# A graph-attention kernel: seven of eight chunks have a slot fetched row by row, 56 rows by SyncE's queue and 72 by ScalarE's, into a buffer of four places

## The edit

The period of the loops over chunks becomes eight. Before, chunks with t mod 4 = 0 had no row-fetched slot, and now only chunks with t mod 8 = 0 have none, so GpSimd gathers 24 slots in one chunk of eight and 23 in the seven others, where it was 24 in one of four. Each row-fetched slot now belongs to one chunk's fetch work as a whole: SyncE's queue issues 56 rows, in two groups of 28, for the next chunk, and ScalarE's queue issues 72 rows for the chunk after the next, in groups of 22 and 22 ahead of the emptying of the sums, and 28 after it. In the one chunk of eight whose target has no such slot neither queue fetches rows. The buffer `own` has four places for three. The fetched slot is always the last of its chunk, and the lifted slot always the one before it. A 128x512 tile of the last stage, `mask4`, moves into the shared `arena`.

```diff
--- before.py
+++ after.py
@@ -28,10 +28,12 @@
 SLOTS = CHUNK + 1
 CUT = 16
 ROUND_OF = 4
-OWN_A_ROUND = 3
-HALF = 64
-A_STEP = OWN_A_ROUND * HALF // ROUND_OF
+PERIOD = 8
+BY_SP = 56
+BY_ACT = P - BY_SP
 AT_ONCE = 32
+SP_PARTS = ((0, 28), (28, 56))
+ACT_PARTS = ((0, 22), (22, 44), (44, 72))
 ARENA = 22604
 LIFT = CHUNK - 2
 SPAN = 7
...
@@ -344,37 +345,29 @@
                 return (0, CUT) if t == T - 1 else (CUT, CHUNK)
             return 0, CHUNK
 
-        def own_of(t, r):
-
-
-            if isinstance(t, int) and (t == 2 or t >= T - 1):
-                return None
-            return r - 1 if r else None
+        def has_own(t, r):
+
+
+            return r != 0 and not (isinstance(t, int) and (t < 1 or t >= T - 1))
+
+        def has_lift(t):
+
+
+            return not (isinstance(t, int) and (t < ROUND_OF - 1 or t >= T - 1))
+
+        def by_pool(t, r):
+
+
+            return [*range(LIFT), *([] if has_lift(t) else [LIFT]), *([] if has_own(t, r) else [CHUNK - 1])]
 
         def gathered(t, r, turn):
 
 
-            if r % 2:
-                return LIFT * (2 * turn + (r + 1) // 2) + 1
             if isinstance(t, int) and t == 0:
                 return CHUNK
-            both = LIFT + CHUNK - 1
-            return both * turn + (2 * CHUNK if r else 2 * CHUNK - LIFT + (1 if isinstance(t, int) and t == T - 1 else 0))
-
-        def has_lift(t):
-
-
-            return not (isinstance(t, int) and (t < ROUND_OF - 1 or t >= T - 1))
-
-        def lift_slot(r):
-
-
-            return LIFT if r else CHUNK - 1
-
-        def places(at, size):
-
-
-            return [((at + i) // HALF, (at + i) % HALF) for i in range(size)]
+            if r % 2:
+                return LIFT * (PERIOD // 2 * turn + (r + 1) // 2) + 1
+            return LIFT * (PERIOD // 2 * turn + r // 2) + CHUNK + 1 + turn + (2 if isinstance(t, int) and t == T - 1 else 0)
 
         def flat(ap):
             return ap.rearrange("p h s -> p (h s)")
@@ -446,11 +439,11 @@
                 return starts
 
             def fetch(start, j, run):
-                sp.dma_start(own_bytes[run:run + 1, j, :], table_bytes[None, bass.ds(start, ROW_BYTES)]).then_inc(own_in[j][run // HALF], 16)
+                sp.dma_start(own_bytes[run:run + 1, j, :], table_bytes[None, bass.ds(start, ROW_BYTES)]).then_inc(own_in[j][0 if run < BY_SP else 1], 16)
 
             def load_own(q):
-                sp.dma_start(own_sp[0:1, 0:OWN_A_ROUND * HALF].rearrange("p (j i) -> p j i", i=HALF),
-                             own_ids[None, bass.ds(q * OWN_A_ROUND, OWN_A_ROUND), 0:HALF]).then_inc(own_sp_in, 16)
+                sp.dma_start(own_sp[0:1, 0:ROUND_OF * BY_SP].rearrange("p (j i) -> p j i", i=BY_SP),
+                             own_ids[None, bass.ds(q * ROUND_OF, ROUND_OF), 0:BY_SP]).then_inc(own_sp_in, 16)
 
             def stage(i):
                 lo, hi, to = staged_rows[i]
...
@@ -498,34 +491,35 @@
 
             def load_chunk(t, b, before, r, turn):
                 at_least(sp, terms_ready, t - 1)
-                if r == ROUND_OF - 1 and not (isinstance(t, int) and t >= T - ROUND_OF):
-                    load_lift(turn + 1)
+                if r % ROUND_OF == ROUND_OF - 1 and not (isinstance(t, int) and t >= T - ROUND_OF):
+                    load_lift(PERIOD // ROUND_OF * turn + r // ROUND_OF + 1)
                 if not isinstance(t, int) or t >= 2:
                     load_ids(t, b)
                     load_feats(t, b)
                 sp.dma_start(seed_c[:, b, :, :], seeds_v[:, bass.ds(t * (CHUNK * H), CHUNK * H)].rearrange("p (c h) -> p c h", h=H)).then_inc(seed_in[b], 16)
 
-            def fetch_half(t, i, r, turn):
-                if isinstance(t, int) and not ROUND_OF <= t < T - 1:
+            def fetch_part(t, part, r, turn):
+                of = (r + 1) % PERIOD
+                if (isinstance(t, int) and not 2 <= t < T - 2) or not has_own(t + 1, of):
                     return
-                if r == 0 and i == 0:
-                    sp.wait_ge(own_sp_in, 16 * (turn + 1))
+                j, q = of % ROUND_OF, PERIOD // ROUND_OF * turn + (r + 1) // ROUND_OF
+                if part == SP_PARTS[0] and (of in (1, ROUND_OF) or isinstance(t, int) and t == 2):
+                    sp.wait_ge(own_sp_in, 16 * (q + 2))
                     sp.sem_inc(queue_past, 1)
-                at = r * A_STEP + i * (A_STEP // 2)
-                starts = pick(at, A_STEP // 2)
-                if at + A_STEP // 2 == OWN_A_ROUND * HALF and not (isinstance(t, int) and t == T - 2):
-                    load_own(turn + 1)
-                for start, (j, run) in zip(starts, places(at, A_STEP // 2)):
-                    fetch(start, j, run)
+                starts = pick(j * BY_SP + part[0], part[1] - part[0])
+                if j == ROUND_OF - 1 and part == SP_PARTS[-1] and not (isinstance(t, int) and t == T - 3):
+                    load_own(q + 1)
+                for run, start in enumerate(starts):
+                    fetch(start, j, part[0] + run)
 
             def load_fetch_store(t, b, before, r, turn):
                 load_chunk(t, b, before, r, turn)
-                fetch_half(t, 0, r, turn)
+                fetch_part(t, SP_PARTS[0], r, turn)
                 if not (isinstance(t, int) and t < 2):
                     store_running(t - 2)
-                fetch_half(t, 1, r, turn)
-
-            fourwise(sp, T, load_fetch_store, after=3)
+                fetch_part(t, SP_PARTS[1], r, turn)
+
+            roundwise(sp, T, load_fetch_store, after=3)
             for t in range(T - 2, STEPS):
                 store_running(t)
 
@@ -599,7 +593,7 @@
                 pool.wait_ge(src_in[b], 16 * (before + 1))
                 pool.sem_inc(pool_past, 1)
                 last = isinstance(t, int) and t == T - 1
-                for c in range(CUT if last else lift_slot(r) if has_lift(t) else CHUNK if own_of(t, r) is None else CHUNK - 1):
+                for c in range(CUT) if last else by_pool(t, r):
                     gather(rows[:, b, c, :], table, src_c[:, b, c:c + 1]).then_inc(rows_in[b], 16)
                 if last:
                     for c in range(CUT, CHUNK):
...
@@ -775,11 +769,11 @@
                 return starts
 
             def fetch(start, j, run):
-                act.dma_start(own_bytes[run:run + 1, j, :], table_bytes[None, bass.ds(start, ROW_BYTES)]).then_inc(own_in[j][run // HALF], 16)
+                act.dma_start(own_bytes[run:run + 1, j, :], table_bytes[None, bass.ds(start, ROW_BYTES)]).then_inc(own_in[j][0 if run < BY_SP else 1], 16)
 
             def load_own(q):
-                act.dma_start(own_act[0:1, :].rearrange("p (j i) -> p j i", i=HALF),
-                              own_ids[None, bass.ds(q * OWN_A_ROUND, OWN_A_ROUND), HALF:P]).then_inc(own_act_in, 16)
+                act.dma_start(own_act[0:1, :].rearrange("p (j i) -> p j i", i=BY_ACT),
+                              own_ids[None, bass.ds(q * ROUND_OF, ROUND_OF), BY_SP:P]).then_inc(own_act_in, 16)
 
             def exps(t, b):
                 lo, hi = slots_of(t)
@@ -803,32 +797,33 @@
                 act.activation(dump[:, 0:hi - lo, 0:W].rearrange("p c (h w) -> p h w c", h=H), narrow4(sums[:, :, :, :], slots)[:, :, :, 1:slots], ACT.Copy)
                 act.activation(dump[:, 0:hi - lo, W:RW].rearrange("p c h -> p h c"), narrow(top[:, b, :, :], slots)[:, :, 1:slots], ACT.Copy).then_inc(dump_ready, 1)
 
-            def fetch_half(t, i, r, turn):
-                if isinstance(t, int) and not 2 <= t <= T - 4:
+            def fetch_part(t, part, r, turn):
+                of = (r + 2) % PERIOD
+                if (isinstance(t, int) and not 1 <= t <= T - 4) or not has_own(t + 2, of):
                     return
-                step, q = (r + 2) % ROUND_OF, turn + (r + 2) // ROUND_OF
-                if step == 0 and i == 0:
-                    act.wait_ge(own_act_in, 16 * q)
+                j, q = of % ROUND_OF, PERIOD // ROUND_OF * turn + (r + 2) // ROUND_OF
+                if part == ACT_PARTS[0] and (of in (1, ROUND_OF) or isinstance(t, int) and t == 1):
+                    act.wait_ge(own_act_in, 16 * (q + 1))
                     act.sem_inc(queue_past, 1)
-                at = step * A_STEP + i * (A_STEP // 2)
-                starts = pick(at, A_STEP // 2)
-                if at + A_STEP // 2 == OWN_A_ROUND * HALF and not (isinstance(t, int) and t == T - 4):
+                starts = pick(j * BY_ACT + part[0], part[1] - part[0])
+                if j == ROUND_OF - 1 and part == ACT_PARTS[-1] and not (isinstance(t, int) and t == T - 4):
                     load_own(q + 1)
-                for start, (j, run) in zip(starts, places(at, A_STEP // 2)):
-                    fetch(start, j, HALF + run)
+                for run, start in enumerate(starts):
+                    fetch(start, j, BY_SP + part[0] + run)
 
             def weigh_fetch_empty(t, b, before, r, turn):
                 exps(t, b)
                 widen(t, b)
```

(75 more changed lines are left out.)

## The computation

```python
h = (node_features @ W_node.T).reshape(num_nodes, H, HD)
e = (edge_features @ W_edge.T).reshape(num_edges, H, HD)
src, tgt = (edge_indices[0], edge_indices[1])
h_src = h[src]
h_tgt = h[tgt]
att_in = jnp.concatenate([h_src, h_tgt, e], axis=-1)
att = jnp.sum(att_in * a, axis=-1)
att = jnp.where(att > 0, att, 0.2 * att)
m = jnp.maximum(jax.ops.segment_max(att, tgt, num_segments=num_nodes), 0.0)
ex = jnp.exp(att - m[tgt])
...
denom = jax.ops.segment_sum(ex, tgt, num_segments=num_nodes) + (num_edges - deg)[:, None] * jnp.exp(-m)
w = ex / denom[tgt]
h_prime = jax.ops.segment_sum(w[:, :, None] * h_src, tgt, num_segments=num_nodes)
return h_prime.reshape(num_nodes, H * HD)
```

## Baseline

| | before |
|---|---|
| device time, median of 3 runs | 4084.4 us |
| the profiled execution: its own time / its span | 4086.06 us / 4084.3 us |
| GpSimd busy (its indirect DMAs) | 3050.7 us, 75% |
| TensorE matmul busy | 3084.3 us, 76% |
| VectorE busy | 3032.9 us, 74% |
| ScalarE busy | 1311.8 us, 32% |
| mean busy share of the 16 DMA engines, 1900 to 2148 us | 0.46 to 0.48 |
| row fetches issued, SyncE's queue / ScalarE's queue | 6016 / 5760 |

### Its profile

One profiled execution on the slowest core, in us unless ns is written; L12 is line 12 of the kernel. 1 busy time (PEld: TensorE's weight loads), 2 busy tenths in 40 slices (PEclk: granted clock), 3 DMA queues, 4 the chain that ended last, 5 costly groups with the idle time before them and its releaser, 6 DMA issues.

```text
span 4084.3 us, 65801 instructions
## 1 busy us (share of the span) xinstructions
PE 3084.3 (76%) x13984; PEld 1830.7 (45%) x13984; DVE 3032.9 (74%) x4216; ACT 1311.8 (32%) x927; POOL 3050.7 (75%) x3222
## 2 busy tenths in 40 slices
PE   4205888888888888889888878888888888888800
PEld 4203545444545454545444544454444444554400
DVE  7357787877787878777878787878777877787753
ACT  3203333333333333333333333333333333333320
POOL 6777777777777777777777777777777777777757
PEclk7556787878788878787887887878778878878755
DMA  7604444444444444445444444444444444444434
GB/s 207 214 20 134 152 145 154 143 148 148 157 140 154 142 156 140 152 143 161 141 154 138 160 140 153 142 158 144 153 144 153 144 152 142 155 144 152 144 117 147
DMA packets 242811, 600.97 MB, mean 147 GB/s; under 512 B 127392, under 2 KB 152187, under 8 KB 225178
## 3 DMA queue, kind: packets, MB, share of 16 engines
q1 hardware_dynamic: 126470, 378.18, 25.9%
q0 software_dynamic: 104288, 216.72, 20.5%
q10 hardware_dynamic: 11700, 3.09, 0.5%
HBM read 360.01 MB, written 237.68 MB: 146 GB/s over the span
## 4 chain that ended last, share of the span: by engine, by line
POOL 52%; issue 22%; DVE 14%; DMA 4%; ACTq 3%; ACT 2%; PE 2%; SPq 1%; POOLq 0%; DVEq 0%
POOL rows L550 49%; DVE sums L1035 5%; DVE banks L1135 5%; ACTq L778 3%; POOL seeds L553 2%; DMA rows<-table,src_c 2%; DMA src_c<-in_src 1%; POOL dump L550 1%; PE banks L646 1%; ACT fade_w L795 1%; ACT dump L803 1%; DMA dump<-running,last_idx 1%; DVE arena L943 1%; PE banks L639 1%; DVE arena L951 0%
## 5 line engine op out<-in xcount | busy, mean ns | idle before, releaser
L550 POOL DMA_INDIRECT rows<-table,src_c x2912 | 2757.1, 947 | 892.9 <-issue 878.8
L706 PE MATMUL banks<-arena 128*128 128x512 bf16 (+1 forms) x10164 | 2260.0, 388 | 3.6 <-DVE arena L1064 3.2
L706 PEld LDWEIGHTS banks<-arena 128*128 128x128 bf16 x10164 | 1045.1, 104 | 1191.8 <-issue 331.8
L687 PE MATMUL banks<-wscore,feat_c 128*128 128x8 f32 x3250 | 675.2, 349 | 741.7 <-DVE banks L1135 720.4
L803 ACT ACTIVATE dump<-sums 128x3300 f32<-128x3300 f32 (+1 forms) x126 | 776.0, 6159 | 1417.1 <-DVE sums L1035 1417.1
L687 PEld LDWEIGHTS banks<-wscore,feat_c 128*128 128x128 f32 x3250 | 663.6, 315 | 797.3 <-DVE banks L1135 552.8
L1035 DVE TENSOR_TENSOR_SCAN sums<-fade_w,banks 128x1716 f32<-128x1716 f32 (+1 forms) x252 | 932.7, 3701 | 8.7
L1135 DVE TENSOR_TENSOR banks<-rows,banks 128x1650 f32<-128x1650 f32 (+2 forms) x252 | 761.9, 3024 | 0.0
L795 ACT ACTIVATE fade_w<-fade 128x3432 f32<-128x3432 f32 (+1 forms) x126 | 383.9, 3046 | 151.9 <-DVE fade L1125 151.9
L1096 DVE TENSOR_TENSOR att<-att,own 128x4 f32<-128x4 f32 x92 | 15.8, 172 | 457.5 <-DMA rows<-table,src_c 429.1
L787 ACT ACTIVATE expd<-expo 128x100 f32<-128x100 f32 (+1 forms) x126 | 36.0, 286 | 821.2 <-issue 512.5
(11 more groups left out here) (172 smaller groups left out, 1102.5 us busy)
## 6 DMA issues: line engine op xcount, KB each, us to landing
running<-dump SPq DMA_DIRECT2D x124, 1700.0 KB
feat_c<-in_feats SPq DMA_DIRECT2D x125, 832.0 KB
own<-table SPq DMA_DIRECT2D x6016, 0.5 KB
own<-table ACTq DMA_DIRECT2D x5760, 0.5 KB
rows<-table,src_c POOLq DMA_INDIRECT x2912, 2.5
rows<-in_x SPq DMA_DIRECT2D x21, 448.0 KB, 4.0
table<-arena SPq DMA_DIRECT2D x14, 462.0 KB, 5.2
out<-fade_w SPq DMA_DIRECT2D x14, 448.0 KB, 4.7
```

The lines of the kernel that those rows point to most:

```text
L550: return pool.indirect_dma_start(to, None, rows_of, bass.IndirectOffsetOnAxis(ap=idx, axis=0))
L687: last = pe.matmul(banks[:, 7, SCORES + i * 2 * H:SCORES + (i + 1) * 2 * H], feat_c[:, b, i, :], wscore[:, :, :].rearrange("p a h -> p (a ...
L706: last = pe.matmul(spans_at[:, lo:hi], one_hot[:, 1 - b, g, :], parted[:, g, a, lo:hi], start=(g == 0 and a == 0), stop=(g == SPANS - 1 an ...
```

## Forecast, written ahead of the run

The prediction took ScalarE's issuing loop as the bound: 251 us for eight chunks against 232.5 before, 18 us more, 15 times, is +275 us, plus a little for slow issues. Predicted: 4370 us, range 4290 to 4450.

## On the chip

The kernel now needs 20.1% more time.

The changed kernel takes 4905.57 us, the median of four runs (4902.3 to 4909.27), against 4084.51 us before: a ratio of 1.2012, 95% interval 1.1997 to 1.2027. It is 821 us slower.

What follows compares the result with a forecast made beforehand.

Steps and rivals of the forecast that it cites:

- the pace moves from GpSimd's gathers to ScalarE's issuing: In the chunk loop: ScalarE's loop, nearly as long as GpSimd's before, becomes the longer; eight chunks take 251 us against 232.5.
- The gain from 15 gathers fewer: On GpSimd: one gather in eight chunks goes, about 15 in all at 1.25 us each, saving 19 us.
- The price of a fetch: In ScalarE's queue: each row-fetch issue takes 0.32 us, from 24 issues in 7.69 us; 44 take 14.1 us.
- The price of the second list read: In ScalarE's queue before the sums are emptied: reading the second list of registers takes an estimated 1.3 us.
- The second group of 28 fetches: On ScalarE, from emptying the sums to the end of the group: 12.75 us, scaled from 10.93 for 24.
- The loop as a whole: ScalarE, one exponential to the next: 26.4 us before; after, 31.1 in five of eight chunks and 33.4 in two.
- Eight chunks: ScalarE's sum over one period: 5 x 31.1 + 2 x 33.4 + 24 + 4.4 = 251 us, against 232.5 before.
- the new list: In ScalarE's loop, where a list is loaded: 2.3 us more, making the loop 33.4 us in two of eight chunks.
- the chunk without fetches: The one chunk of eight in which ScalarE fetches no rows: it catches up and takes an estimated 24 us.
- the wrap of the loop: At the loop's wrap, from the end of the fetches to the next exponential: ScalarE loses 4.37 us more.

## Afterwards

### Why the prediction's direction was right and its size wrong

**The cause of the outcome.** ScalarE issues 72 row fetches a chunk where it issued 48, with one more read of a list of row addresses into registers, and these no longer hide behind its waits. With ScalarE put back to 48 fetches and one wider DMA, and all else of the change kept, the kernel took 4069.9 us; changed in full it takes 4905.6. Of the difference of 836 us, 491 are from one detail, where the second list of addresses starts. With groups of 24, 20 and 28 rows for 22, 22 and 28, so that the second read starts 96 bytes into its list and not 88, the kernel took 4414.5 us. The other 345 (4414.5 less 4069.9) go with the 24 fetches more and the third read at its ordinary price; with that read left out altogether the kernel took 4338.5 us, so about 269 of the 345 go with the fetches.

**That the pace moves from GpSimd's gathers to ScalarE's issuing: right.** ScalarE's queue went from 3% to 61% of the chain of waits, and the wait of the instruction that empties the sums is ended by ScalarE's own queue.

**The gain from 15 gathers fewer, put at 19 us: borne out in size.** With 48 fetches and one wider DMA the kernel was 15.0 us faster than before (4084.89 less 4069.9), ratio 0.9965. Its other differences from the kernel before (SyncE's 56 rows, the loops of eight) weren't priced apart from the gathers.

**The price of a fetch, 0.32 us: right.** With 72 fetches kept and the second list not read, the first 44 take 13.83 us, 0.31 each.

**The price of the second list read, put at 1.3 us: this is the step that failed.** It was what remained of 10.93 us in the kernel before once 24 fetches were taken off at twice the time of 12; the record of that kernel's read itself is 1.66 us, for 24 values, and all reads there start at multiples of 96 bytes. In the changed kernel the read takes 5.0 us in every chunk. It isn't the number of values: 32 from byte 48 on took 2.26 us. It isn't what goes before: a ScalarE computation in between left it at 5.02, and with 24 fetches ahead it took 1.56 and with 14 ahead 6.72. It isn't SyncE's store of the running sums, which was issued 10.7 us or more before it. It is the start: from byte 96 on 20 values took 1.56 us, from 88 on 22 took 5.10, from 56 on 30 took 6.72. With groups of 24, 20 and 28 the median of the second read fell from 5.02 to 1.54 us and that of the first from 1.88 to 1.68, 3.7 a chunk, which over the 106 chunks with fetches is about 390 of the 491 us. Most of the rest lies behind the emptying of the sums: from there to the next exponential these chunks took 14.78 us on average and 13.55 with the new groups, and fetch issues of more than 0.5 us fell from 553 to 293. The Trainium skill, "Runtime: NRT & Kernel Launch", section "Instruction fetch mechanics", puts a TENSOR_LOAD, which that page describes as one of registers from HBM, at about 200 ns a register even in bulk. The lists here lie in SBUF. The reads off the multiple of 16 come near that figure, with 0.23 and 0.22 us a value (5.10 / 22, 6.72 / 30); those on it took 0.07 (2.26 / 32), and there the measurement decides.

**The second group of 28 fetches, put at 12.75 us from the emptying to the next exponential: too short by 2 us.** It took 14.8 (2048.25 to 2063.03). Single issues take up to 1.05 us there, behind SyncE's store of the running sums, where the median is 0.214. The five such issues in that chunk sum to 4.35 us, 3.3 more than five medians. That they fall beside the store holds over the whole kernel (540 of 553 issues of more than 0.5 us end within 7 us of one); that the store causes it wasn't tested by a change to it.

**The loop as a whole.** It was put at 31.1 us, and 33.4 where a new list is loaded; the trace has 37.4 and 37.7 (2063.03 to 2100.76). Eight chunks were put at 251 us and take 289.4. Of these 38 us the second read makes 27 (7 times 3.8) and the second group 14 (7 times 2.0). Three smaller terms were off too and partly cancel: the new list was put at 2.3 us and cost 0.3, the chunk without fetches at 24 and took 21.9, and the wrap of the loop at 4.4 and cost about 6.0 (43.4 less 37.4). With groups of 24, 20 and 28 two loops in a row took 31.4 and 32.6 us, and the kernel's 4414.5 us lie inside the range of 4290 to 4450 us that was given for the full change. So the forecast nearly fits a kernel with an ordinary second read, in part by luck, as its chunks with fetches took 33.3 us on average, the wrap included, where the sum had 32.4.

### What to carry to other kernels

Before more small DMAs are put on an engine's queue, add up issues and register reads from one wait to the next: while they fit in the engine's idle time they cost next to nothing, and what exceeds it is added to every turn. Here 48 issues a chunk left ScalarE's queue at 2 to 3% of the chain of waits, and 24 more, with a third read at its ordinary price, cost 345 us. When a list of registers is cut into parts, start each part at a multiple of 16 bytes (of four 32-bit values): a start at byte 96 for 88 gave back 491 us here. Look at the records of the read itself in the trace, since a merged row of fetches hides it. The Trainium skill, "DMA: Bandwidth & Descriptors", section "Issuing engines are not separate DMA queues", says that the time to initiate a DMA is usually small relative to the DMA; with rows of 528 bytes it is 0.31 us a row, and here it set the pace of the kernel.

### What the runs showed of the hardware

- A read of a list into ScalarE's registers (TENSOR_LOAD) took 0.96 us for 12 values, 1.40 for 14, 1.56 for 20, 1.66 for 24 and 2.26 for 32 where it started at a multiple of 16 bytes from the tile's start, and 5.10 for 22 and 6.72 for 30 where it started 8 bytes off one. A size that is no multiple of four costs little more by itself: 22 values from byte 0 on took 1.88 (median of 106). Starts 4 or 12 bytes off were not tried.
- A read that starts at a multiple of 16 can be long too, when it falls beside SyncE's store of 1700 KB. With ScalarE at 48 fetches and one wider DMA, 100 of its 212 reads of 24 values took more than 1.75 us, up to 5.15, and all of these began between 0.5 us before and 4.9 us after the issue of a store; from 0.7 us behind the store on, the later they began, the shorter they were as a rule. A store, a read just behind it and a read 15 us behind it:

```profile
2020.93 0.39 SPq L490 DMA_DIRECT2D running<-dump  x1
L767 ACTq TENSOR_LOAD <-own_act x1: 4909/4909/4909, 2021.3 to 2021.3; - x1
L767 ACTq TENSOR_LOAD <-own_act x1: 1673/1673/1673, 2035.8 to 2035.8; - x1
```

- The same kind of read on SyncE's own queue took 5.14 us for 28 values directly behind the store (issued at 2016.62) and 1.84 behind the loads of a chunk, in the changed kernel; both start at a multiple of 16. No run changed the store, so what holds the reads there stays open:

```profile
2016.62 0.39 SPq L489 DMA_DIRECT2D running<-dump  x1
...
L436 SPq TENSOR_LOAD <-own_sp x1: 5140/5140/5140, 2017.0 to 2017.0; - x1
L436 SPq TENSOR_LOAD <-own_sp x1: 1842/1842/1842, 2003.7 to 2003.7; - x1
```
